# Head 9 as words in the first query tile, one weight piece a tile later, and tile 6's row statistics on VectorE

**Profiler page.** How to read it: one execution, slowest core, us unless ns; L and a number is a source line. 1 busy time by engine, 2 the same in 40 slices (tenths; PEclk the granted TensorE clock), 3 DMA queues, 4 the chain that set the end, 5 groups by cost and what they waited for, 6 DMA issues and landing times. The chain is left out here.

```text
span 737.9 us, 15776 instructions
## 1 busy us (share of the span) xinstructions
PE 625.1 (85%) x5298; PEld 328.2 (44%) x5298; DVE 564.6 (77%) x916; ACT 461.7 (63%) x555; POOL 405.6 (55%) x457
## 2 busy tenths in 40 slices
PE   7999999667777777777767777799999999999992
PEld 3444444223434344443434355445555555555551
DVE  4997778998999999999999987683746637456330
ACT  6334359788888989898989896243534435344321
POOL 5264356646577878787878773224335443354403
PEclk9999999998999999999999988799999999999997
DMA  7777767999979999999999995258796887967804
GB/s 252 194 152 168 167 138 127 176 206 161 182 143 196 196 190 199 181 201 182 199 185 199 189 166 164 61 195 198 204 250 141 225 229 176 245 168 198 138 2 57
DMA packets 317492, 129.16 MB, mean 175 GB/s; under 512 B 292484, under 2 KB 292484, under 8 KB 317448
## 3 DMA queue, kind: packets, MB, share of 16 engines
q1 hardware_dynamic: 310272, 112.38, 70.6%
q0 software_dynamic: 7168, 16.26, 10.5%
q10 hardware_dynamic: 8, 0.01, 0.0%
HBM read 44.33 MB, written 12.06 MB: 76 GB/s over the span
## 5 line engine op out<-in xcount | busy, mean ns | idle before, releaser
L1012 ACT ACTIVATE work<-spare,exp_bias 128x2048 uint8<-128x2048 f32 (+1 forms) x128 | 255.2, 1995 | 31.1 <-POOL exp_bias L663 19.7
L1328 DVE TENSOR_SCALAR_CACHE_REDUCE spare<-psum,q_step_now 128x1024 f32<-128x1024 f32 x128 | 162.4, 1273 | 2.4 <-PE psum L1751 2.2
L657 POOL CAST work<-work 128x2048 int16<-128x2048 uint8 x71 | 134.2, 1892 | 33.9 <-DMA work<-work 29.2
L1319 DVE TENSOR_SCALAR_CACHE_REDUCE spare<-psum,q_step_now 128x2048 f32<-128x2048 f32 x64 | 150.3, 2348 | 1.2 <-PE psum L1751 1.0
L1751 PE MATMUL psum<-keys_region,work 128*128 128x512 f16 x256 | 75.0, 395 | 45.9 <-DVE spare L1328 26.1
L790 POOL DMA_INDIRECT work<-x_rows,slot_tok x32 | 51.6, 1613 | 97.8 <-DVE slot_w L1520 74.0
L1751 PE MATMUL psum<-keys_region,bias_hl 128*128 128x512 f16 x256 | 71.4, 385 | 29.4 <-DVE spare L1328 23.0
L802 POOL DMA_INDIRECT out_dram<-keys_region,slot_tok x32 | 51.8, 1617 | 73.5 <-ACT keys_region L1091 66.5
L1711 PEld LDWEIGHTS psum<-values_region,work 128*128 128x128 f16 x2048 | 67.5, 96 | 31.2 <-POOL work L657 11.1
L1588 PE MATMUL psum<-work,spare 128*128 128x480 f16 (+1 forms) x396 | 79.2, 360 | 0.9 <-DVE work L1493 0.9
L1588 PE MATMUL psum<-work,keys_region 128*128 128x480 f16 x384 | 78.9, 366 | 0.0
(11 more groups left out here) (222 smaller groups left out, 1019.1 us busy)
## 6 DMA issues: line engine op xcount, KB each, us to landing
spare<-in_L_ffn_Wd_dram SPq DMA_DIRECT2D x8, 1024.0 KB, 15.6
spare<-in_L_ffn_Wg_dram SPq DMA_DIRECT2D x7, 1024.0 KB
spare<-in_L_ffn_Wu_dram SPq DMA_DIRECT2D x7, 1024.0 KB, 11.1
work<-in_ctx_dram SPq DMA_DIRECT2D x3, 1024.0 KB, 5.8
work<-work SPq DMA_TRANSPOSE x174, 3.7
token_region<-in_L_xattn_Wkv_dram SPq DMA_DIRECT2D x2, 1024.0 KB, 6.1
resid<-in_x_dram SPq DMA_DIRECT2D x2, 1024.0 KB, 8.4
out_dram<-work SPq DMA_DIRECT2D x8, 256.0 KB, 2.6
```

The lines of the kernel that those rows point to most:

```text
L657: nc.gpsimd.tensor_copy(p_T_int[h % 4], pair_bytes[h % 4]).then_inc(unpacked, 1)
L1012: nc.scalar.activation(p_out, scores, ACT.Exp, bias=exp_bias[:, h % 4:h % 4 + 1], scale=-1.0, accum_out=p_sum[:, h:h + 1]).then_inc(exp_do ...
L1319: nc.vector.tensor_scalar(staged[h % 4], psum[:, at:at + 4, :].rearrange("p b k -> p (b k)"), q_step_now[:, h:h + 1], None, ALU.mult, ALU.min,
L1328: nc.vector.tensor_scalar(staged[h % 4][:, 1024 * c:1024 * c + 1024], psum[:, at:at + 2, :].rearrange("p b k -> p (b k)"), q_step_now[:, h ...
```

**Starting point.**

- time, median of 3 runs: 740.58 us (740.33 to 745.12)
- profiled execution: time, span: 739.61 us, 737.9 us
- TensorE busy, VectorE busy: 85%, 77% of the span
- 160 to 172 us (end of tile 0): VectorE 9.64 of 12 us, DMA share 0.97, granted clock 0.75
- 172 to 215 us (tile 1): VectorE 42.30 of 43 us, DMA share 1.03
- 215 to 435 us (tiles 2 to 7): VectorE 219.68 of 220 us, DMA share 0.97
- 448 to 462 us (behind the last pass): VectorE 11.34, TensorE 9.22, ScalarE 7.55 of 14 us
- 481 to 738 us (experts): TensorE 242.89 of 257 us, granted clock 0.98

**Computes.**

```python
x = x + xattn(layernorm(x), ctx)          # q, k, v and the probabilities are rounded to 8-bit steps
#   attn = softmax(q @ k.T) ; attn = round(attn / s) * s  (s = row max / 255)
#   out  = attn @ v ; out @ Wp + bp
h = layernorm(x)
w = golden_weights(h, Wr)                 # sigmoid, a zone test, top 2 as the fallback
x = x + sum_e w[:, e] * ((silu(h @ Wg[e]) * (h @ Wu[e])) @ Wd[e])
```

**Patch.**

- Tile 0 takes head 9 as words: no unpacking by GpSimd there, and a direct transposition. Tiles 1 to 7 keep it as bytes.
- The first 256 KB piece of the first expert's gate weights, loaded behind tile 0's head 6, is now loaded behind tile 1's head 14.
- The tiles' row transposition moves from behind head 10 to behind head 11, but stays in tile 7; tile 7's row store moves from behind head 13 to behind head 10. GpSimd adds tile 6's rows one head later.
- Tile 6's norm, which ScalarE and GpSimd made in 1 square pass, 9 small steps and 1 scaling pass, is made by VectorE with `bn_stats`, ahead of the copies of head 14's turned probabilities.
- ScalarE cuts tile 6's rows before the copies of head 15's turned probabilities, not after the last projection's inputs.
- TensorE takes the logits of tile 5 and the values of heads 10 and 11 in another order, with 4 filler products instead of 2 in another place.

```diff
--- before.py
+++ after.py
@@ -47,6 +47,7 @@
 PROJECT_AT = (10, 10, 12, 12)
 BYTE_HEADS = (0, 2, 4, 6, 8, 9, 10, 12, 14)
 NB = len(BYTE_HEADS)
+FIRST_HEADS = tuple(range(0, H, 2))
 SCORE_BANKS = ((2, 0), (4, 0), (2, 4), (0, 4))
 SCORES_BEFORE = ((-2, -1), (0, 2), (2, 3), (4, 6))
 GATED = (slice(0, QT - 2), slice(QT - 2, QT))
@@ -63,12 +64,19 @@
 
 def unpacked_by(i, h):
 
-    return NB * i + BYTE_HEADS.index(h) + 1
+    if isinstance(i, int) and i == 0:
+        return FIRST_HEADS.index(h) + 1
+    return NB * i + BYTE_HEADS.index(h)
 
 
 def unpacked_earlier(i, h):
 
     return unpacked_by(i, h - 4) if h >= 4 else unpacked_by(i, h + H - 4) - NB
+
+
+def as_bytes(i, h):
+
+    return h in (FIRST_HEADS if isinstance(i, int) and i == 0 else BYTE_HEADS)
 
 
 class Steps:
@@ -460,10 +468,10 @@
                     if not first or h >= 4:
                         if h % 2 == 0:
                             sp.wait_ge(unpacked, unpacked_earlier(i, h))
-                        elif h not in BYTE_HEADS:
+                        elif not as_bytes(i, h):
                             sp.wait_ge(pv_done, H * i + h - h % 4 - 4 + PV_RANK[h % 4])
                         passed()
-                    if h in BYTE_HEADS:
+                    if as_bytes(i, h):
                         sp.dma_start_transpose(pair_T[h % 4], p_pairs[h % 4]).then_inc(probsT_in[h % 4], 16)
                     else:
                         sp.dma_start_transpose(p_T[h % 4], p_bits[h % 4]).then_inc(probsT_in[h % 4], 16)
@@ -471,8 +479,9 @@
                         transpose_values(DK - 1)
                     if first and h in (3, 4):
                         transpose_queries(DK - 1, range(h - 3, h - 2))
-                    if h == 8 and i < QT - 1 or first and h == 6:
-                        sp.wait_ge(v_rounded, DK)
+                    if h == 8 and i < QT - 1 or i == 1 and h == 14:
+                        if first:
+                            sp.wait_ge(v_rounded, DK)
                         load_piece(i + 1 if h == 8 else 0)
                     if h == 5 and not first:
                         transpose_attention(i - 1)
@@ -480,9 +489,9 @@
                         transpose_attention(i, 1)
                     if h == 2 and after_rows:
                         add_to_output(i - 2)
-                    if h == 10 and after_rows:
+                    if h == (10 if count < H else 11) and after_rows:
                         turn_rows(i - 2)
-                    if h == 13 and after_rows:
+                    if h == (10 if count < H else 13) and after_rows:
                         keep_rows(i - 2)
 
             transpose_tile(0, True, False)
@@ -730,14 +739,14 @@
             for b in range(2):
                 pool.wait_ge(qT_in[b], 16 * QT // 2)
             next_queries(1, 0)
-            for h in (6, 8, 9, 10):
+            for h in (6, 8, 10):
                 unpack(0, h)
             attention_half(0, 0, True)
             unpack(0, 12)
 
             def attention_tile(i, after_rows, following):
                 if not following:
-                    add_at, half_at = 12, 13
+                    add_at, half_at = 13, 13
                 else:
                     add_at, half_at = 14, 15
                 for h in range(H if following else H - 2):
@@ -777,7 +786,6 @@
             with pool.Fori(2, QT - 1) as i:
                 attention_tile(i, True, True)
             attention_tile(QT - 1, True, False)
-            deviation_ended(QT - 2, deviation_begun(QT - 2))
             rows_low(QT - 2)
 
 
@@ -1002,10 +1010,10 @@
                         act.wait_ge(edge_bias, H + HQ * i - HQ + (h + 1) // 2 + 1)
                     if not first or h >= 4:
                         act.wait_ge(probsT_in[h % 4], 64 * i + 16 * (h // 4))
-                    words = h not in BYTE_HEADS or not following and h == H - 2
+                    words = not as_bytes(i, h) or not following and h == H - 2
                     if words and h % 2 == 0:
                         act.wait_ge(unpacked, unpacked_by(i, 10))
-                    if h == 13:
+                    if h == 13 and not first:
                         act.wait_ge(unpacked, unpacked_by(i, 9))
                     scores = staged[h % 4] if words else staged[h % 4].rearrange("p (c k) -> p c k", c=2)
                     p_out = p_words[h % 4] if words else p_bytes[h % 4]
@@ -1039,19 +1047,17 @@
                 nc.scalar.activation(g_inh[:, tiles, :], bank(LOGIT_BANKS[n])[:, tiles.start * E:tiles.stop * E].rearrange("p (t e) -> p t e", e=E),
                                      ACT.Exp, scale=r_temp[:, 0:1]).then_inc(gate_exp, 1)
 
-            square_rows(QT - 2)
+            cut_rows(QT - 2)
+            exp_logits(0)
             for g in range(DK):
                 act.wait_ge(probs_turned[1], g + 1)
                 nc.scalar.activation(last_T[1][:, 512 * g:512 * g + 512], bank(PROB_BANKS[1][g]), ACT.Copy, scale=SUBNORMAL).then_inc(probsT_out[1], 1)
-            exp_logits(0)
             act.wait_ge(att_ready, 2 * QT)
             nc.scalar.activation(att_hl[:, 1, 0, :], att[:, 256:512], ACT.Copy).then_inc(att_hi, 1)
-            normalise_rows(QT - 2)
             for l in range(2):
                 act.wait_ge(last_turned, len(TURNED_FIRST) + l + 1)
                 nc.scalar.activation(att_T[:, DK + 2 * l:DK + 2 * l + 2, :].rearrange("p k t -> p (k t)"), bank(3 + l)[:, 0:256], ACT.Copy
                                      ).then_inc(attT_out, 1)
-            cut_rows(QT - 2)
             act.wait_ge(exp_done, H * QT)
             cut_weights(0, 0, 0)
             cut_weights(0, 0, 1)
@@ -1426,14 +1432,21 @@
             dve.wait_ge(q_now_ready, 4 * QT)
             own.link(nc.vector.tensor_copy(slot_now[:, :], token[:, 2, :]))
             nc.vector.tensor_scalar(ident, column[:, :], slot_now[:, 0:1], None, ALU.is_equal).then_inc(ident_ready, 1)
+            dve.wait_ge(x1_added, QT - 1)
+            dve.wait_ge(x1_cut, QT - 2)
+            own.link(nc.vector.bn_stats(ln1_stats[:, 0, :], x1))
+            own.link(nc.vector.bn_aggr(ln1_mv[:, :], ln1_stats[:, 0, :]))
+            own.link(nc.vector.tensor_scalar(var, ln1_mv[:, 1:2], LN_EPS, None, ALU.add))
+            rsqrt(own, var, y, t)
+            nc.vector.tensor_scalar(x1_norm, x1, ln1_mv[:, 0:1], y, ALU.subtract, ALU.mult).then_inc(x1_normed, 1)
             for g in range(DK):
                 dve.wait_ge(probs_turned[0], g + 1)
                 nc.vector.tensor_scalar(last_T[0][:, 512 * g:512 * g + 512], bank(PROB_BANKS[0][g]), SUBNORMAL, None, ALU.mult).then_inc(probsT_out[0], 1)
             invert_sums(QT - 1, 1)
+            closeness(0)
             divide(QT - 1, 1)
             dve.wait_ge(att_hi, 2 * QT)
             nc.vector.tensor_tensor(att_hl[:, 1, 1, :], att[:, 256:512], att_hl[:, 1, 0, :], ALU.subtract).then_inc(att_cut, 1)
-            closeness(0)
             compare(0)
             dve.wait_ge(stored, 16 * (QT - 1))
             dve.wait_ge(x1_normed, QT - 1)
@@ -1785,6 +1798,12 @@
                 attention_tile(i, False)
             def logits(n):
                 for t in range(GATED[n].start, GATED[n].stop):
+                    if t == QT - 3:
+                        pe.wait_ge(scores_taken, 2 * H * QT - 2)
+                        keep_busy(2, 4)
+                        for h in (H - 5, H - 6):
+                            values(QT - 1, h, True)
+                        pe.wait_ge(x1T_in, 16 * (QT - 2))
                     if t == QT - 2:
                         pe.wait_ge(x1T_in, 16 * (QT - 1))
                     if t == QT - 1:
@@ -1820,14 +1839,11 @@
                     turn(bank(b), last_bits[n][:, 512 * g:512 * g + 512], probs_turned[n])
 
             pe.wait_ge(att_taken, 2 * QT - 1)
-            pe.wait_ge(x1T_in, 16 * (QT - 2))
+            pe.wait_ge(x1T_in, 16 * (QT - 3))
             logits(0)
-            for h in (H, H + 1):
-                values(QT - 1, h - (7 if h % 2 else 5), True)
             pe.wait_ge(scores_taken, 2 * H * QT)
             pe.wait_ge(ident_ready, 1)
             turn_probs(0)
-            keep_busy(4, 2)
             turn_probs(1)
             for h in (H + 2, H + 3):
                 values(QT - 1, h - (7 if h % 2 else 5), True)
```

**Effect.** Change in run time: -0.36%.

The changed kernel takes 737.29 us (median of 20 runs, 734.24 to 739.75), and the kernel before, run beside it, 740.26 us (20 runs, 736.88 to 745.12). The ratio is 0.9964, with a 95% interval of 0.9952 to 0.9976: 0.24 to 0.48% faster, 1.8 to 3.6 us. The profiled execution took 736.67 us, with a span of 734.8 us, against 737.9 us.

What follows compares the result with a forecast made beforehand. Attention from tile 1 on was taken as bound by VectorE beside almost full DMA, the experts by TensorE. 1.9 - 0.4 + 0.3 + 0.8 + 0.2 = 2.8 us saved gave 737.9 us, range 735.8 to 740.3.

Steps and rivals of the forecast that it cites:

- The end of tile 0: Tile 0's stall at heads 8 and 9: head 9 as words and 256 KB less ahead save 1.9 of 2.36 us.
- The piece in tile 1: Weight piece moved into tile 1, where DMA is full (1.03) and VectorE already lost 0.7 us: costs 0.4 us.
- Tiles 2 to 7: VectorE bounds attention there, 219.68 of 220 us busy, beside almost full DMA (0.97); the change can hardly save anything.
- Up to the division by the sums: Behind the last pass: head 13's exponential starts 0.56 us earlier, new statistics may delay VectorE's copies; 0.3 us net saved.
- its case for the other side: Tile 1's piece and tile 7's row store each delay transpositions about 1.3 us, cancelling the gain: about 741.5 us.
- Up to the first residual addition: Before the last projection: ScalarE's scaling of tile 6 (0.81 us) leaves the way of the needed copies; 0.8 us saved.
- The last cut: After the last projection: the last cut, at 457.29, no longer waits for tile 6's store; 0.2 us saved.

**Why the prediction was right in sum and wrong in three of its steps.**

The forecast was 737.9 us, from a sum of 2.8 us saved, within 1%; measured were 737.29 us and a ratio of 0.9964 (0.9952 to 0.9976), about 2.7 us. The direction and the size are right, the size in part by luck: three steps failed, two by a loss and one by a gain that was not forecast, and the profiles of the two kernels show only 2.0 of the 2.7 us up to the experts' lists of tokens.

- **Main cause.** Most of the gain lies behind the last pass. From the division by the sums to the slot comparison, with which the lists of tokens begin, the way fell from 16.80 to 15.18 us, by 1.62 us. ScalarE there makes the copies for the last projection ahead of its other work, VectorE has done its first router steps before the division, and the last cut no longer waits for a store. Five profiles with this part of the change took 15.18 to 15.62 us, six without it 16.47 to 16.96 us. The end of tile 0, where TensorE waited for the transpositions and casts of heads 8 and 9 and VectorE with it, gave 1.85 us, of which 0.93 were left at VectorE's last pass and, after a loss told below, 0.37 at the division. The sum is 1.99 us; a second profile of the changed kernel gives 1.39 and 0.29 us. The rest, 0.7 to 1.0 us, isn't settled. All this is against one profile of the kernel before, which took 17.05 us from the slot comparison to ScalarE's first expert result, where the other ten took 15.5 to 16.3 us with the same code, and the expert stage took 255.0 to 260.2 us with the same code.
- **The end of tile 0** was sized right: 1.9 of 2.36 us forecast, 1.85 measured, 2.54 in the second profile. The 0.54 us that stayed in the first are a wait at the lower granted clock (0.50, about 166.5 to 169.9 us), where six products of scores took 2.76 instead of 1.46 us; in the second profile the clock stayed full and the whole stall was gone. The 256 KB piece of weights ahead of head 8's transposition gave more than the cast of head 9. With the piece alone moved VectorE won 1.70 us there, with head 9 as words alone 1.26 us, and with both 1.85 to 2.54 us. The two are not a sum, since each alone opens much of the same gap.
- **The piece in tile 1** was forecast to cost 0.4 us, since DMA is full there and VectorE already lost 0.7 us near the tile's end. That step failed. Tile 1 lost nothing: VectorE was 2.71 us ahead at its end, 0.86 us more than behind tile 0. That isn't the piece's doing either. The 0.7 us of the kernel before were waits at the lower granted clock (0.50 from 207 to 210 us), and the changed kernel had the full clock there; so had a kernel with tiles 0 and 1 untouched, which was 0.95 and 1.14 us ahead at the same point in two profiles.
- **Tiles 2 to 7** were put at nothing in the forecast, as VectorE, 219.68 of 220 us busy, seemed to bound them alone. This is the larger miss. VectorE came in 2.71 us ahead of the kernel before and went out 0.93 us ahead. It waited 1.7 us in these tiles, before 0.2 us. In tile 2 GpSimd's cast was 1.53 us earlier and VectorE 2.56 us. TensorE waited 0.51 us for the cast, and VectorE then 0.63 us for scores. The row transposition moved by one head doesn't explain it alone: a kernel with the change in tiles 0 and 1 but without that move went from 2.23 to 1.54 us ahead, in another run from 1.72 to 0.88. That is about where the changed kernel ended (0.93, in a second profile 0.85) or farther ahead; the move's own cost was not isolated. VectorE was the busiest engine, but the loop through exponential, transposition, cast and values had less than 2.7 us of slack. Which member of that loop sets its pace was not isolated.
- **Up to the division by the sums** the forecast had 0.3 us won. That step failed too: 0.56 us were lost (10.62 us from the last pass before, 11.18 after). Head 13's exponential did start without its wait of 0.56 us. But the store of tile 5's rows now stands ahead of head 11's transposition, and that one landed no earlier (441.67 us, before 441.51) although VectorE was 0.78 us ahead. Head 15's exponential waited 1.25 us for its buffer. With the store behind head 11's transposition this wait was gone and the exponential ended 5.33 us behind the last pass, not 6.76, but head 12's cast waited 1.17 us instead. The forecast had named this cost, in its case for the other side, and left it out of its sum. VectorE's new statistics fitted into its wait, as forecast: its copies began at 443.49 us (443.01 before), and it was TensorE that they waited for last, 0.66 us.
- **Up to the first residual addition** the forecast had 0.8 us from ScalarE's order; 1.15 us were won (4.27 to 3.12 us). With this order alone swapped 0.53 us were won, because VectorE was then busy with the router comparison of the first six tiles when the product was ready. The remaining 0.62 us are about the size of that delay; it is gone in the changed kernel, where these steps (`closeness`) stand ahead of the division. The forecast had not priced that line, and it was not tried alone.
- **The last cut** was forecast to come 0.2 us sooner, as tile 6's store no longer holds it up: 0.24 us (4.67 to 4.43). With ScalarE's order alone swapped, and tile 6 still cut late, this stretch was 5.25 us, and nothing was won from the division to the slot comparison (16.85 us). The new place of the norm, the cut and the store goes with the gain that lasts.

Timed alone, the change in tiles 0 and 1 was at 1.0000 (0.9982 to 1.0017) and, on another chip, at 0.9963 (0.9944 to 0.9981) of the kernel before; the part behind the last pass at 0.9993 (0.9977 to 1.0010) and 0.9982 (0.9963 to 1.0002). Only one of these four intervals excludes no gain, so the shares above rest on the profiles; which part contributes more in time is not shown by these runs.

**What to carry to other kernels.**

Time won by the busiest engine early in a pipelined loop is kept only as far as the other members of the loop can follow: before you book such a gain in full, look at how early their own instructions would come. On DMA engines that are full, ask of each transfer which waited-for transfer stands right behind it; moving a 256 KB load away from ahead of one won 1.70 us, and moving a store ahead of another one ended the exponential behind it 0.5 to 0.75 us later than in the kernel before. When two profiles differ by 1 us in a stretch that no edit touched, read the granted clock there first: a few us at its lower level went with 0.7 to 1.5 us of VectorE's waits here. In a serial stretch, follow the order of every engine that touches the next step, since a pass moved out of the way on one engine pays only until the next engine's queue.

**What was not expected of the hardware.**

- VectorE was 0.95 and 1.14 us ahead at the end of tile 1 in two profiles of a kernel with the same code in tiles 0 and 1 as the kernel before. The granted clock was 0.50 from 207 to 210 us in the kernel before and 1.00 in those two. VectorE's first pass of head 14 in tile 0 started between 163.17 and 165.18 us in the eleven profiles. A single pair of profiles can't carry a claim of 1 us there.
- The expert stage took 255.0 to 260.2 us from ScalarE's first result to the end with unchanged code, and waits of TensorE of 1.2 to 3.1 us for the transposition of gathered rows appear in six of the eleven profiles.
- In the kernel before, VectorE took up the last sum of weights (L1490) 2.27 us behind the end of the product that it needs (474.59 against 471.37 and 0.95 us), in the changed kernel and the nine other profiles 0.04 us behind it, with no other work between. The row names as the releaser only "remote"; what held it was not tried.
